# 102 of 294 unit scatters of a graph kernel moved from one stage to a later one

## The diff under test

Unit scatters are split in three. The first 40 are issued beside the tables, as before. The next 152 (up to `FIRST_UNITS` = 192) are issued beside the look-up, in lots of 8; from the third lot on, GpSimd first waits until a given number of groups has been looked up. It then waits for all 192 to land. The last 102 (`LATE_UNITS`) are issued in the node pass. For that SP stores their keys (128 x 408 floats, 204 KB) and their places (128 x 102 integers, 51 KB) to memory at the end of its loads in the look-up, and waits for both stores. In the node pass SP first loads both into two new SBUF tensors; GpSimd waits for the two loads, issues the scatters, from its fourth lot on behind a number of finished x groups, and waits for all of them to land.

```diff
@@ -37,7 +37,9 @@
 LOT = 8
 BIG = 1.0e38
 EPS = 1e-5
-REST = 1000
+FIRST_UNITS = 192
+PLACED_WITH_TABLES = 40
+LATE_UNITS = UNITS - FIRST_UNITS
 BUNDLE = 26
 BUNDLES = 62
 ROWS = H * (BUNDLE + 1)
@@ -175,6 +177,8 @@
             "gnn_first_onehot": dram("gnn_first_onehot", [BUNDLES, P]),
             "ffn_keys": dram("ffn_keys", [ffn.grid * P]),
             "ffn_rows": dram("ffn_rows", [NPAD, 20]),
+            "late_keys": dram("late_keys", [P, LATE_UNITS * UNIT]),
+            "late_unit": dram("late_unit", [P, LATE_UNITS], I32),
             "ffn_local_rows": dram("ffn_local_rows", [ffn.grid, P], BF16),
             "ffn_resets": dram("ffn_resets", [ffn.grid, 2, P]),
             "ffn_window_line": dram("ffn_window_line", [ffn.grid], I32),
@@ -199,10 +203,10 @@
             with stage(nc) as sem:
                 step_tables(nc, c, sem, d, gnn, tables, window_hot, scatter.share)
             with stage(nc) as sem:
-                edge_dst_scores(nc, c, sem, d, gnn, tables, window_hot, scatter.share)
+                edge_dst_scores(nc, c, sem, d, gnn, tables, window_hot, scatter.beside_look_up, scatter.keep_late)
         with stage(nc) as sem:
             acc = stream(nc, kept, c, sem, d, gnn, tables, x, wqkv, wout, gamma, key_max)
-            nodes_between(nc, c, sem, d, acc, wgat, fas, fad)
+            nodes_between(nc, c, sem, d, acc, wgat, fas, fad, scatter)
         kept.close()
         gate = ctx.enter_context(nc.sbuf_tensor("gate_of_expert", [P, TILES, 4], F32))
         with ExitStack() as kept:
@@ -213,7 +217,7 @@
                 with stage(nc) as sem:
                     chunk_tables(nc, c, sem, d, ffn, tables, window_ends, window_hot)
                 with stage(nc) as sem:
-                    edge_dst_scores(nc, c, sem, d, ffn, tables, window_hot, lambda pool, n: gather.share(pool, AHEAD))
+                    edge_dst_scores(nc, c, sem, d, ffn, tables, window_hot, lambda pool, looked: gather.share(pool, AHEAD))
             with stage(nc) as sem:
                 acc = edge_stream(nc, kept, c, sem, d, ffn, tables, gather, w1, b1, w2, b2)
             with stage(nc) as sem:
@@ -893,7 +897,7 @@
             transposes(nc, None, act, jobs, pt, turned, taken, c.ident[:])
 
 
-def edge_dst_scores(nc, c, sem, d, g, e, window_hot, beside):
+def edge_dst_scores(nc, c, sem, d, g, e, window_hot, beside, keep=None):
 
     t = g.tag
     S = 32
@@ -930,7 +934,7 @@
 
         @block.gpsimd
         def _(pool):
-            beside(pool, REST)
+            beside(pool, looked)
 
         @block.sync
         def _(sp):
@@ -943,6 +947,8 @@
                              ).then_inc(rows_in[n], 16)
 
             pairs(sp, load)
+            if keep is not None:
+                keep(sp)
 
         @block.vector
         def _(dve):
@@ -1705,25 +1711,56 @@
 
 
     def __init__(self, c, d, rows):
-        self.rows, self.done = rows, 0
+        self.keys, self.unit, self.done, self.first = rows.keys, rows.unit, 0, 0
+        self.late_keys, self.late_unit = d["late_keys"], d["late_unit"]
         self.out = d["ffn_keys"].rearrange("(r k) -> r k", k=UNIT)
         self.scattered = [c.held.enter_context(c.nc.semaphore("edge_units_scattered%d" % k)) for k in range(3)]
+        self.late_stored, self.late_loaded = (c.held.enter_context(c.nc.semaphore("late_units_" + n)) for n in ("stored", "loaded"))
 
     def share(self, pool, n):
 
-        end = min(UNITS, self.done + n)
-        for u in range(self.done, end):
-            lot = u // LOT
+        for u in range(self.done, self.done + n):
+            lot, v = u // LOT, u - self.first
             if lot >= 2:
                 pool.wait_ge(self.scattered[(lot - 2) % 3], 16 * LOT * ((lot - 2) // 3 + 1))
             pool.indirect_dma_start(
-                out=self.out, out_offset=bass.IndirectOffsetOnAxis(ap=self.rows.unit[:, u:u + 1], axis=0),
-                in_=self.rows.keys[:, u * UNIT:(u + 1) * UNIT], in_offset=None, bounds_check=ROOM - 1,
+                out=self.out, out_offset=bass.IndirectOffsetOnAxis(ap=self.unit[:, v:v + 1], axis=0),
+                in_=self.keys[:, v * UNIT:(v + 1) * UNIT], in_offset=None, bounds_check=ROOM - 1,
                 oob_is_err=False).then_inc(self.scattered[lot % 3], 16)
-        if end == UNITS and self.done < end:
-            for k in range(3):
-                pool.wait_ge(self.scattered[k], 16 * sum(u // LOT % 3 == k for u in range(UNITS)))
-        self.done = end
+        self.done += n
+
+    def landed(self, pool):
+        for k in range(3):
+            pool.wait_ge(self.scattered[k], 16 * sum(u // LOT % 3 == k for u in range(self.done)))
+
+    def beside_look_up(self, pool, looked):
+
+        while self.done < FIRST_UNITS:
+            lots = (self.done - PLACED_WITH_TABLES) // LOT
+            if lots >= 2:
+                pool.wait_ge(looked, lots * 5 // 2 - 3)
+            self.share(pool, LOT)
+        self.landed(pool)
+
+    def keep_late(self, sp):
+        sp.dma_start(self.late_keys, self.keys[:, FIRST_UNITS * UNIT:UNITS * UNIT]).then_inc(self.late_stored, 16)
+        sp.dma_start(self.late_unit, self.unit[:, FIRST_UNITS:UNITS]).then_inc(self.late_stored, 16)
+        sp.wait_ge(self.late_stored, 32)
+
+    def load_late(self, sp, keys, unit):
+        self.keys, self.unit, self.first = keys, unit, FIRST_UNITS
+        sp.dma_start(keys[:], self.late_keys).then_inc(self.late_loaded, 16)
+        sp.dma_start(unit[:], self.late_unit).then_inc(self.late_loaded, 16)
+
+    def beside_nodes(self, pool, x_out):
+
+        pool.wait_ge(self.late_loaded, 32)
+        while self.done < UNITS:
+            lot = (self.done - FIRST_UNITS) // LOT
+            if lot >= 3:
+                pool.wait_ge(x_out, (lot - 1) // 2)
+            self.share(pool, min(LOT, UNITS - self.done))
+        self.landed(pool)
 
 
 class ChunkTables:
@@ -2371,7 +2408,7 @@
     return ACC
 
 
-def nodes_between(nc, c, sem, d, acc, wgat, fas, fad):
+def nodes_between(nc, c, sem, d, acc, wgat, fas, fad, scatter):
 
     W = D // H
     E = 4
@@ -2414,6 +2451,8 @@
         ST = sb("stats", [P, GT, 6])
         MV = sb("mean_var", [P, 2, GT, 2])
         HO = sb("h_out", [P, 2, GT, H * E + H])
+        LK = sb("late_keys", [P, LATE_UNITS * UNIT])
+        LU = sb("late_unit", [P, LATE_UNITS], I32)
         PT = s.enter_context(nc.psum_tensor("mid_turn_ps", [P, BANKS, 512], F32))
         PH = s.enter_context(nc.psum_tensor("mid_h_ps", [P, BANKS, 512], F32))
         block = s.enter_context(nc.Block())
@@ -2470,6 +2509,7 @@
 
         @block.sync
         def _(sp):
+            scatter.load_late(sp, LK, LU)
             sp.dma_start(WG[:, :, 0:16], wgat.rearrange("(k i) e -> i k e", k=2)).then_inc(loaded, 16)
             sp.dma_start(AT[:, 0, :], fas.rearrange("h e -> (h e)").partition_broadcast(P)).then_inc(loaded, 16)
             sp.dma_start(AT[:, 1, :], fad.rearrange("h e -> (h e)").partition_broadcast(P)).then_inc(loaded, 16)
@@ -2496,6 +2536,10 @@
             for q in (x_stored, h_stored):
                 sp.wait_ge(q[0], 16 * (GROUPS // 2 + 1))
                 sp.wait_ge(q[1], 16 * (GROUPS // 2))
+
+        @block.gpsimd
+        def _(pool):
+            scatter.beside_nodes(pool, x_out)
 
         @block.tensor
         def _(pe):
```

## The program it belongs to

```python
xn = _layernorm(x)
x = x + _L0_gnn_ref(xn, W, a_src, a_dst, src, dst) + _L0_mix_ref(xn[None], Wqkv, Wout, gamma)[0]
x = x + _L0_ffn_ref(_layernorm(x)[None], W_gat, ..., edge_index)[0]

# _L0_gnn_ref: softmax over a node's incoming edges (200000, sorted by dst), then a weighted sum
e = leaky_relu(es[src] + ed[dst])
alpha = ex / segment_sum(ex, dst)[dst]
out = segment_sum(alpha[:, :, None] * z[src], dst)

# _L0_ffn_ref: the same with 131072 unsorted edges; its result routes each node to 2 of 4 experts
a = leaky_relu(a_src[src] + a_dst[dst])
scores = layernorm(segment_sum(h[src] * softmax_by_dst(a), dst) + b_gat).mean over heads
out = sum over the two best experts of w_e * (gelu(x @ W1[e] + b1[e]) @ W2[e] + b2[e])
```

## Baseline

| | us |
|---|---|
| median of 3 runs (5435.33 to 5439.48) | 5437.72 |
| the profiled execution's own time | 5427.64 |
| its span, first to last instruction | 5425.9 |
| look-up stage | 397 to 770 |
| stream | 770 to 3020 |
| node pass | 3020 to 3123 |

### One profiled run, no edit

One profiled execution on the slowest core, in us unless ns is written; L12 is line 12 of the kernel. 1 busy time (PEld: TensorE's weight loads), 2 busy tenths in 40 slices (PEclk: granted clock), 3 DMA queues, 4 the chain that ended last, 5 costly groups with the idle time before them and its releaser, 6 DMA issues. The chain is left out here.

```text
span 5425.9 us, 58167 instructions
## 1 busy us (share of the span) xinstructions
PE 3235.8 (60%) x14771; PEld 2421.9 (45%) x14771; DVE 2985.2 (55%) x6897; ACT 1836.9 (34%) x6008; POOL 3243.9 (60%) x3144
## 2 busy tenths in 40 slices
PE   5627205676666666666655644377777777777720
PEld 4527204455444444444433534255555555555520
DVE  9958315666666777777766685133333333333326
ACT  1100004555555676767655400122222222222200
POOL 0048777777777777777776037666666666664000
PEclk8755557888888888888877655677777777777755
DMA  3128314444444444444433345212112224553017
GB/s 116 63 71 290 96 45 113 113 114 111 112 113 111 121 121 123 122 123 120 110 106 91 99 158 184 61 39 39 34 36 39 39 38 39 39 38 32 29 16 284
DMA packets 326257, 508.01 MB, mean 94 GB/s; under 512 B 101771, under 2 KB 248642, under 8 KB 314077
## 3 DMA queue, kind: packets, MB, share of 16 engines
q0 software_dynamic: 126320, 232.73, 21.6%
q1 hardware_dynamic: 193214, 265.77, 15.1%
q10 hardware_dynamic: 6444, 6.40, 0.3%
HBM read 425.31 MB, written 79.45 MB: 93 GB/s over the span
## 5 line engine op out<-in xcount | busy, mean ns | idle before, releaser
L1422 POOL DMA_INDIRECT gnn_gathered<-gnn_rows,gnn_src x1612 | 1656.8, 1028 | 545.7 <-issue 422.2
L1873 POOL DMA_INDIRECT ffn_gathered<-ffn_rows,ffn_src x1216 | 1241.8, 1021 | 597.2 <-issue 360.2
L1510 PE MATMUL gnn_step_ps<-gnn_scaled,gnn_dst_onehot 128*128 128x260 f32 x3224 | 1121.2, 486 | 597.5 <-DVE gnn_scaled L1604 502.8
L1449 ACT ACTIVATE gnn_scaled<-gnn_gathered,gnn_edge_weights 128x65 f32<-128x65 f32 x4464 | 1129.6, 336 | 506.1 <-PE gnn_step_ps L1510 505.7
L1510 PEld LDWEIGHTS gnn_step_ps<-gnn_scaled,gnn_dst_onehot 128*128 128x128 f32 x3224 | 695.3, 235 | 871.6 <-DVE gnn_scaled L1604 610.6
L1624 DVE TENSOR_TENSOR gnn_sums<-gnn_sums,gnn_step_ps 128x260 f32 x1612 | 680.5, 422 | 239.9 <-PE gnn_step_ps L1510 113.6
L2045 DVE TENSOR_TENSOR exp_out<-exp_out_ps,exp_b 128x256 f32<-128x256 f32 x196 | 83.3, 425 | 996.6 <-PE exp_out_ps L2001 996.6
L1993 PE MATMUL exp_hidden_ps<-exp_xn_turned,exp_w 128*128 128x512 f32 (+1 forms) x832 | 473.4, 702 | 28.7 <-ACT exp_hidden L2024 15.2
L2176 PE MATMUL ffn_sum_ps<-ffn_scaled,ffn_dst_onehot 128*128 128x24 f32 x2432 | 419.7, 337 | 44.9 <-DVE ffn_scaled L2262 44.9
L2176 PEld LDWEIGHTS ffn_sum_ps<-ffn_scaled,ffn_dst_onehot 128*128 128x128 f32 x2432 | 415.1, 272 | 61.0 <-DVE ffn_scaled L2262 61.0
L2001 PE MATMUL exp_out_ps<-exp_w,exp_hidden 128*128 128x256 f32 x1568 | 411.3, 410 | 0.0
(11 more groups left out here) (421 smaller groups left out, 4399.0 us busy)
## 6 DMA issues: line engine op xcount, KB each, us to landing
nn_local_rows_everywhere<-gnn_local_rows SPq DMA_DIRECT2D x52, 1024.0 KB
fn_local_rows_everywhere<-ffn_local_rows SPq DMA_DIRECT2D x40, 1024.0 KB
gnn_gathered<-gnn_rows,gnn_src POOLq DMA_INDIRECT x1612
expert_rows<-exp_out SPq DMA_DIRECT2D x196, 128.0 KB, 1.8
sum_expert_rows<-expert_rows SPq DMA_DIRECT2D x12, 2048.0 KB, 9.2
ffn_gathered<-ffn_rows,ffn_src POOLq DMA_INDIRECT x1216, 2.6
ffn_kept_states<-ffn_states SPq DMA_DIRECT2D x38, 384.0 KB, 2.5
mix_xn_transposed<-xn_transposed SPq DMA_DIRECT2D x98, 128.0 KB
```

The lines of the kernel that those rows point to most:

```text
L1422: pool.indirect_dma_start(out=G[:, n, u, :], out_offset=None, in_=d[t + "_rows"], in_offset=bass.IndirectOffsetOnAxis(ap=e.src[:, st:st + ...
L1449: last = act.activation(ZW[:, st % BUF, h * F:(h + 1) * F], G[:, i % 2, u, h * F:(h + 1) * F], ACT.Copy, scale=W[:, i % 2, h, u:u + 1])
L1510: pe.matmul(ps[:, st % BUF, 0:g.row], OH[:, st // PIECE % 2, u % PIECE, :], ZW[:, st % BUF, :], start=True, stop=True).then_inc(multiplied, 1)
L1873: pool.indirect_dma_start(out=self.out[:, j % GATHERED, u, :], out_offset=None, in_=self.rows, in_offset=bass.IndirectOffsetOnAxis(ap=self ...
```

## A guess before measuring

GpSimd's scatters, running alone after the look-up's own work, were taken as the bound; -130.2 us there and +54.4 us in the node pass give -75.8 us, 5437.7 to 5362 us, range 5340 to 5390.

## Timing with the edit

The kernel now needs 1.3% less time.

The changed kernel takes 5370.62 us (median of 4 runs, 5363.98 to 5375.13) beside 5438.60 us for the kernel before (4 runs): ratio 0.9872, 95% interval 0.9855 to 0.9890, a gain of 68 us (60 to 79 by the interval). Forecast were 5362 us, range 5340 to 5390, and faster. The profiled execution took 5375.13 us, the longest of the four; that of the kernel before, 5427.64 us, was shorter than all four runs timed here (5435.33 to 5445.46).

The account below looks back on a forecast made before the run.

Parts of the forecast that it names:

- Look-up: GpSimd's tail after the look-up's own work: 102 scatters leave it at 1.276 us each, 130.2 us off the path.
- Look-up waits: GpSimd's 17 new waits on the count of looked-up groups: the counts run ahead, none holds anything, 0 us.
- Stores: SP's two stores of late units in the look-up: landed before 600 us, under GpSimd's 633, price 0.
- Start of the late scatters: Node pass: first scatter 4.3 us after SP's first issue, once both loads land; bounds 3023.4 and 3024.9 us.
- 102 scatters at 1.276 us: Node pass: undisturbed late scatters take 129.8 us, cannot hide in it, and GpSimd becomes its end.
- Stall: Node pass: VectorE's two 2.02 us tensor_tensors per group slow GpSimd's scatters, 18 us in all, bounds 0 and 23.
- Rival (a): Node pass: no stall of the scatters beside VectorE; time 5343 to 5346 us, chance 0.09.
- rival b: Node pass: seven normalising tensor_scalars per group stall GpSimd too, 14 us more; time 5376 to 5384 us, chance 0.13.
- rivals c and d: Node pass: scatters wait for landings, slower, 5469 us at 40 us landing (0.03); or average about 2.2 us, no difference (0.02).
- Exit: End of node pass: GpSimd's drain and barrier put the clears 5.3 us after the last scatter's end, at most 7.5.
- Node pass: Semaphore clears after the pass begin at 3177.6 instead of 3123.2 us, +54.4 us, GpSimd ending last.
- a stream that changes length: Sign in the profile after that would show the prediction wrong; the stream's forecast difference was 0.

## Review

### Why the prediction was right

- **Look-up, -130.2 forecast, -131.0 measured.** Right by each step: 152 scatters beside it, the last ending at 631.48 (633 forecast), VectorE idle 43.56 us before the stream instead of 178.65. Its groups took 189 us from first to last, 4 more than forecast, which is why 48 us of idle time became 44; GpSimd's tail covers it. The same stretch lasted 185 and 178 us in the two traces of the kernel before. Leaving the late scatters out gives 129 us, so all 102 lay on the path.
- **Look-up waits, 0.** Right: no idle time on the count, and the same time without the waits.
- **Stores, 0.** Hidden, though longer than the 4.7 us taken (median issue to landing 5.3 and 5.7 us); the scatters went on to 631 us.
- **Start of the late scatters, 4.3 us after SP's first issue (3.2 to 4.7).** 3.4 us (2911.55 to 2914.95). The 204 KB load landed in 2.4 us, less than the 70 KB row I had taken as the lower end.
- **102 scatters at 1.276 us, 129.8 us.** Right; they became the end of the pass. With the tensor_tensors replaced, first start to last end is 130.4 us.
- **Stall, 18 us (0 to 23).** Mis-sized: 12.6 to 13.2 us (the 142.97 us from first start to last end, less 130.4 or 129.8). The mechanism held. A scatter that starts s after the tensor_tensor starts loses about 2.02 + 0.85 - 0.97 - s; I had taken 1.2 us for each, and the traced pair lost 0.91 and 0.78 because they began 1.0 and 1.1 us into it. Rival (a), no stall, is the pass as it runs with the one-input forms, and not the pass as it is. The Trainium skill, "SBUF — State Buffer", section "Who interferes with whom", infers that a tensor_tensor leaves descriptor generation alone; here 1.88 and 1.75 us beside it, against 0.97 beside the one-input form of the same length, say otherwise.
- **Normalising lines, 0 (rival b).** Right: 0.97 us beside L2503.
- **The scatters' own waits, 0 (rivals c and d).** Right: 0.3 us once, mean 1.10 us, far from the 2.19 us at which the change would lose.
- **Exit, 5.3 us (at most 7.5).** Wrong, the one term outside its bounds: 9.9 us from the last scatter's end to the clears. I took the drain behind 254 scatters for one behind 102, as if it were a constant of a block's end. It grows with the number, in steps; the 254 fell on a cheap place, 3.80 us, the 102 on a dear one, 8.38 us.
- **Gap from SP's last store to the next stage, 50 to 60 us.** 61.6 us (3012.64 to 3074.26), over it by the drain.
- **Node pass, +54.4 forecast, +53.3 measured.** Right as a sum because start (-0.9), stall (-5) and exit (+4.6) nearly cancel: luck in the parts, not precision.
- **Stream unchanged.** Its code is. The prediction named a stream that changes length as a sign of being wrong, and the two traces compared here differ by 23.3 us in it. The kernel before shows 11.7 us between two executions of its own, so the sign was no sign at this size; the range had only a little room for it. Whether a few us belong to the change is open.

### What to carry to other kernels

Work that leaves a stage in which its engine ends last is worth its full time there, but it costs the new stage everything beyond what that stage hides: count the moved instructions against the idle time of the new place, and where both stages end on the same engine, moving more is neutral. Look for the place by the idle time in front of the moved work's first instruction: here 57.5 us in which GpSimd had nothing to do at the end of a stream that other engines were finishing, and 34 scatters there were worth 45 us by the stages, 50 us by the medians. Before you give a stage difference to a change, run the old kernel again and see how far an untouched stage moves by itself.

### What the runs showed that was not expected

The drain of GpSimd behind a block of indirect scatters takes 0.05 us + 0.0817 us for each of n scatters up to 106; with 120 to 192 it is as if there were 104 fewer, with 254 as if 208 fewer, each to within 0.01 us. In these blocks GpSimd first waits for all landings, so that the drain stands alone. In the stream's block it has no such wait, and the record of 13.17 us begins before the last gathers have run:

```profile
2856.48 0.95 POOL L1428 DMA_INDIRECT gnn_gathered<-gnn_rows,gnn_src  x1 [0.30 <-issue]
...
L1343 POOLq DRAIN  x1: 13167/13167/13167, 2848.6 to 2848.6; - x1
```

From the last gather's end at 2857.43 to the drain's end at 2861.78 it is 4.35 us; this rule gives 4.30 for 1612 less 15 x 104 = 52. With the 34 scatters behind them, 1646 in all, it gives 7.08, and 7.09 us were measured. It does not give the 7.9 us behind the 160 gathers of the second graph's look-up, nor the 7.4 to 7.9 us behind the 53 indirect DMAs of the tables stage (4.4 by the rule). What is worked off there, and what is worked off in between, is open: no run looked at it apart from the count.

The stream's length varied from 2249 to 2273 us between traces in which its code is the same, at a mean granted clock of 0.81 to 0.82. The gathers' time above 946 ns summed to 132 us in the shortest and 150 us in the longest. Of these, 95 and 105 us lie at gathers that run mostly beside the two-input one-hots of VectorE. How gathers and one-hots meet may thus make a part of the 23 us; this was not tested, and it is not the whole.
